# The first unit of two passes gathered three stores early, its late rows added by matrix products

**Profile.** How to read it: one execution, slowest core, us unless ns; L and a number is a source line. 1 busy time by engine, 2 the same in 40 slices (tenths; PEclk the granted TensorE clock), 3 DMA queues, 4 the chain that set the end, 5 groups by cost and what they waited for, 6 DMA issues and landing times.

```text
span 7308.5 us, 86680 instructions
## 1 busy us (share of the span) xinstructions
PE 3966.5 (54%) x21983; PEld 3694.1 (51%) x21983; DVE 3729.8 (51%) x9515; ACT 2918.3 (40%) x5691; POOL 4431.0 (61%) x4701
## 2 busy tenths in 40 slices
PE   4444444444444355555555555555666666666666
PEld 3444444444444344444444444445666666666666
DVE  3333333333333444444444444445777777777777
ACT  2222222222222144444444444444555555555555
POOL 4666666666666466666666666645666666666663
PEclk6555555555555555555555555555555555555555
DMA  5322222222222122222222222222222222222221
GB/s 118 62 52 52 52 52 52 52 51 52 52 54 53 39 53 55 54 54 54 54 55 58 54 56 55 55 53 66 74 74 74 74 74 74 74 74 74 76 74 49
DMA packets 329059, 444.74 MB, mean 61 GB/s; under 512 B 138906, under 2 KB 230454, under 8 KB 328400
## 3 DMA queue, kind: packets, MB, share of 16 engines
q0 software_dynamic: 150112, 217.85, 16.2%
q10 hardware_dynamic: 25824, 132.87, 5.8%
q1 hardware_dynamic: 153040, 93.06, 5.1%
HBM read 407.90 MB, written 39.55 MB: 61 GB/s over the span
## 4 chain that ended last, share of the span: by engine, by line
another core or an unknown queue 37%; DVE 26%; issue 22%; ACT 11%; PE 2%; DVEq 1%; ACTq 1%; DMA 0%; POOL 0%; SPq 0%; POOLq 0%
DVE most L1343 4%; DVE psum L1338 3%; DVE share L1403 3%; ACT away L1719 3%; ACT L1752 2%; ACT L1756 2%; DVE psum L1631 2%; DVE psum L1621 2%; DVE near L1617 2%; DVE prob L1569 2%; DVE mix L1423 1%; ACT hot_t L1721 1%; DVE parts L1383 1%; DVE hot L1587 1%
## 5 line engine op out<-in xcount | busy, mean ns | idle before, releaser
L1086 POOL DMA_INDIRECT rows<-tab,idx_now x4653 | 4392.6, 944 | 2792.9 <-issue 1406.4
L1393 DVE TENSOR_SCALAR share_prev<-psum,prev_all 128x4 f32<-128x4 f32 x258 | 57.1, 221 | 2273.4 <-remote 2266.6
L2224 PE MATMUL psum<-own,hot_t 112*128 112x64 f32 x3126 | 698.4, 422 | 877.5 <-DVE mix L1575 753.9
L2129 PE MATMUL psum<-share,rows 128*65 128x132 f32 (+10 forms) x6240 | 1174.0, 380 | 0.0
L2224 PEld LDWEIGHTS psum<-own,hot_t 112*128 112x128 f32 x3126 | 676.6, 331 | 904.0 <-issue 652.0
L2129 PEld LDWEIGHTS psum<-share,rows 128*65 128x65 f32 x6240 | 1090.2, 223 | 5.5
L1788 ACT ACTIVATE sums<-psum 65x448 f32<-65x448 f32 x260 | 140.4, 540 | 2072.9 <-remote 2065.2
L2156 PE MATMUL psum<-w_next,turned 65*112 65x72 f32 x262 | 83.5, 421 | 1117.1 <-ACT turned L1792 1117.1
L2240 PE MATMUL psum<-hot,prob 128*128 128x112 f32 x3120 | 667.7, 407 | 32.0 <-issue 32.0
L2240 PEld LDWEIGHTS psum<-hot,prob 128*128 128x128 f32 x3120 | 647.5, 318 | 32.2 <-issue 31.7
L2156 PEld LDWEIGHTS psum<-w_next,turned 65*112 65x112 f32 x262 | 58.1, 282 | 1140.0 <-ACT turned L1792 961.8
(11 more groups left out here) (253 smaller groups left out, 6542.7 us busy)
## 6 DMA issues: line engine op xcount, KB each, us to landing
rel_t<-rel_row ACTq DMA_DIRECT2D x128, 672.0 KB
rows<-tab,idx_now POOLq DMA_INDIRECT x4653
rel_t<-rel_runs ACTq DMA_DIRECT2D x64, 672.0 KB
own<-tab SPq DMA_DIRECT2D x262, 63.0 KB
cut<-cut_row SPq DMA_DIRECT2D x130, 120.2 KB
tab<-row SPq DMA_DIRECT2D x131, 112.0 KB
tab<-row SPq DMA_DIRECT2D x131, 63.0 KB
own<-tab SPq DMA_DIRECT2D x131, 56.0 KB
```

What stands on the lines that cost most here:

```text
L1086: nc.gpsimd.indirect_dma_start(rows_of[p][:, G * c.s + j, 0:D] if raw else rows_of[p][:, G * c.s + j, :], None, x if raw else halves[p], b ...
L2129: done = nc.tensor.matmul(summed[:, :, LO[j]:HI[j]], rows_g[:, at + j, 0:D + 1], of[:, j, :, 0:SUBS[j]], start=not opened, stop=j == chunk ...
L2224: done = nc.tensor.matmul(added3[:, j, :], hot_t[k][:, P * j:P * j + P], own3[c.s][:, 0:D], start=True, stop=True)
```

**Timings so far.**

| what | value |
|---|---|
| time, median of 3 runs | 7310.52 us (7308.57 to 7311.05) |
| the profiled execution's own time | 7310.31 us |
| its span in the profile | 7308.5 us |
| PE, busy | 3966.5 us (54%) |
| DVE, busy | 3729.8 us (51%) |
| ACT, busy | 2918.3 us (40%) |
| POOL, busy | 4431.0 us (61%) |
| indirect DMAs issued by POOL (L1086) | 4653, 944 ns of POOL each |
| chain of waits, largest share | another core or an unknown queue, 37% |

**Reference program.**

```python
xw = (x @ W).reshape(n, H, D)                      # H = 4, D = 64
logits = leaky_relu(a_src[src] + a_dst[dst], 0.2)  # a_src, a_dst: einsum of xw with att_src, att_dst
ex = exp(logits - segment_max(logits, dst)[dst])
alpha = ex / (segment_sum(ex, dst)[dst] + 1e-16)
gat = segment_sum(xw[src] * alpha[..., None], dst).mean(axis=1) + bias
...
h = relu(gat1(x) + x @ lW1 + lb1)
x = layernorm(x + gat2(h) + h @ lW2 + lb2)
ef = concat([x[src], x[dst]])
att = relu(ef @ W_lin.T + b_lin)
alpha = softmax of att over the edges of one dst
x = layernorm(x + segment_sum(alpha * ef, dst) @ W_out.T + b_out)
```

**Modification.** Indices of unit 0 of the second and third pass that point at nodes from the start of unit 128 on are replaced by the index of a row of zeros, and the 12 gathers of this unit wait for all stores but the last three; the gathers of unit 1 wait for all stores, as those of unit 0 did. The last unit's rows lie in a buffer of their own, so that the rows of the last three units stay in place. ScalarE makes for each of these three units a matrix of ones (112 nodes by 1,536 edges) in the last ten units of a pass. TensorE multiplies them with the rows (3 times 12 products of 112 x 128 by 72 or 128 columns, f32) after the last row is done, and VectorE adds the result to the gathered rows ahead of all else that uses them. VectorE's copies of all indices for the third pass (runs_of_edges) move ahead of the split of the first units' own rows.

```diff
+    LATE = 3
+    NOWHERE = 2 * NT - 1
+    ZEROED = (P + LATE * W) // 4
+    assert 4 * ZEROED == P + LATE * W and ZEROED <= P
...
+        src_wide = prob3[0][0:W, :, :].rearrange("p c d -> p (c d)").bitcast(I32)
+        fix_away = prob3[1][0:W, :, :].rearrange("p c d -> p (c d)")
+        fix_banks = ((psum[:, 512:512 + 7 * HALF], bank_s[:, 0:5 * HALF]),
+                     (psum[:, 512:1024], bank_s[:, 0:512], bank_h[:, 0:512]))
+        fix_chunks = ((0, 7, G), (0, 4, 8, G))
+
+        def row_of(c):
+            return row_end if c.at_least(NU - 1) else row[c.k]
+
+        def row3_of(c):
+            return row3_end if c.at_least(NU - 1) else row3[c.k]
...
-            for t in range(3):
-                sp.dma_start(tab[t][N:NT, :], zeros[0:NT - N, 0:tab[t].shape[1]]).then_inc(table1_out, 16)
+            sp.dma_start(tab[0][N:NT, :], zeros[0:NT - N, 0:2 * HALF]).then_inc(fills_out, 16)
+            for t in (1, 2):
+                w = tab[t].shape[1]
+                sp.dma_start(tab[t][NT - 4 * ZEROED:NT, :].rearrange("(p r) c -> p r c", r=4),
+                             zeros[0:ZEROED, 0:w].unsqueeze(1).to_broadcast([ZEROED, 4, w])).then_inc(fills_out, 16)
...
-                        sp.dma_start(end_i[:, :], bass.AP(dst.tensor, (FULL - 1) * UE, [[0, P], [UE, 2]])).then_inc(end_in, 16)
+                        sp.dma_start(end_i[:, :], bass.AP(dst.tensor, (NU - LATE) * UE, [[0, P], [UE, LATE]])).then_inc(end_in, 16)
+                        sp.dma_start(src_wide, src[0:UE].partition_broadcast(W)).then_inc(end_in, 16)
...
-                if p > 0:
-                    pool.wait_ge(row_stored, 32 * NU * p)
                 for c in units(pool):
                     n = NU * p + c.u
+                    if p > 0 and c.below(2):
+                        pool.wait_ge(row_stored, 32 * (NU * p if c.at_least(1) else NU * p - LATE))
+                        pool.sem_inc(go, 1)
...
+            def early_indices(p, table, done):
+
+                nc.vector.tensor_copy(idx_f[:, p - 1, :], table[:, 0, :]).then_inc(prep_step, 1)
+                dve.wait_ge(prep_step, done + 1)
+                nc.vector.tensor_scalar(idx_far[:, p - 1, :], idx_f[:, p - 1, :], fix_two[:, 0:1], float(NOWHERE),
+                                        ALU.is_ge, ALU.mult).then_inc(prep_step, 1)
+                dve.wait_ge(prep_step, done + 2)
+                nc.vector.tensor_tensor(idx_early[:, p - 1, :], idx_f[:, p - 1, :], idx_far[:, p - 1, :], ALU.max).then_inc(idx_made, 1)
+
+            def late_nodes():
+
+                dve.wait_ge(end_in, 32)
+                nc.vector.tensor_copy(end_f[:, :], end_i[:, :]).then_inc(prep_step, 1)
+                dve.wait_ge(prep_step, 64)
+                nc.vector.tensor_scalar(end_row[:, :], end_f[:, :], row_no[:, 0:1], None, ALU.add).then_inc(prep_step, 1)
+                nc.vector.tensor_scalar(fix_two[:, :], end_f[:, 0:1], 2.0, None, ALU.mult).then_inc(prep_step, 1)
+                dve.wait_ge(prep_step, 66)
+                nc.vector.tensor_tensor(fix_far[:, :], end_row[:, 0:LATE - 1], end_f[:, 1:LATE], ALU.is_ge).then_inc(prep_step, 1)
+                nc.vector.tensor_copy(fix_row[:, LATE - 1:LATE], end_row[:, LATE - 1:LATE]).then_inc(prep_step, 1)
+                dve.wait_ge(prep_step, 68)
+                nc.vector.scalar_tensor_tensor(out=fix_row[:, 0:LATE - 1], in0=fix_far[:, :], scalar=4.0 * OUTSIDE,
+                                               in1=end_row[:, 0:LATE - 1], op0=ALU.mult, op1=ALU.add).then_inc(prep_step, 1)
+                dve.wait_ge(prep_step, 69)
+                nc.vector.tensor_scalar(fix_bias[:, :], fix_row[:, :], -1.0, None, ALU.mult).then_inc(prep_step, 1)
+                nc.vector.tensor_copy(end_at[:, :], fix_row[:, LATE - 2:LATE]).then_inc(prep_step, 1)
+                dve.wait_ge(idx_made, 4)
+                early_indices(1, idx_all, 71)
+                nc.vector.memset(row_end[:, OW:HALF], 0.0).then_inc(prep_step, 1)
+                nc.vector.memset(row_end[:, HALF + D:HALF + D + 1], 1.0).then_inc(prep_step, 1)
+                nc.vector.memset(row_end[:, HALF + GW:2 * HALF], 0.0).then_inc(prep_step, 1)
+
+            def add_late(p):
+
+                rows_0 = rows_of[p]
+                dve.wait_ge(first_in[0], first_landed(p, unit(0)))
+                dve.wait_ge(rows_in[0], rest_landed(p, unit(0)))
+                dve.wait_ge(fix_made, p)
+                for bank, j0, j1 in zip(fix_banks[p - 1], fix_chunks[p - 1], fix_chunks[p - 1][1:]):
+                    nc.vector.tensor_tensor(rows_0[:, j0:j1, :], rows_0[:, j0:j1, :],
+                                            bank.rearrange("p (j c) -> p j c", j=j1 - j0), ALU.add).then_inc(fixed, 1)
 
             nc.vector.memset(sums_last, 0.0).then_inc(cleared, 1)
             for p in range(2):
+                if p == 1:
+                    runs_of_edges()
+                    dve.wait_ge(runs_made, 2 * RUNS * RUNS + 3)
+                    early_indices(2, idx_run, 76)
+                    add_late(p)
                 for u in range(2):
...
+                    if p == 0 and c.at_least(NU - 11) and c.below(NU - 10):
+                        late_nodes()
...
             one_hots3(unit(0))
+            add_late(2)
+            dve.wait_ge(fixed, 5)
             turn_begins(unit(0))
...
+            def stage_early(p):
+                act.wait_ge(idx_made, 4 + p)
+                nc.scalar.activation(idx_now[:, 0, :], idx_early[:, p - 1, :], ACT.Copy).then_inc(idx_staged, 1)
+
+            def late_one_hots(p, w):
+
+                done = 2 * (LATE * p + w)
+                if p == 0 and w == 0:
+                    act.wait_ge(end_in, 32)
+                    act.wait_ge(prep_step, 73)
+                else:
+                    act.wait_ge(fix_ready, done)
+                if p == 1 and w == 0:
+                    act.wait_ge(fix_made, 1)
+                edges = src_wide if p == 0 else src_wide.rearrange("k (i j a) -> k j i a", i=RUNS, a=QUAD)
+                nc.scalar.activation(fix_away if p == 0 else fix_away.rearrange("k (j i a) -> k j i a", i=RUNS, a=QUAD),
+                                     edges, ACT.Abs, bias=fix_bias[0:W, w:w + 1]).then_inc(fix_ready, 1)
+                act.wait_ge(fix_ready, done + 1)
+                nc.scalar.activation(fix_hot[:, w, :], fix_away, ACT.Relu, bias=ones[0:W, 0:1], scale=-1.0).then_inc(fix_ready, 1)
...
+                    act.wait_ge(fixed, 2)
...
+                    for w in range(LATE):
+                        if c.at_least(NU - 10 + 2 * w) and c.below(NU - 9 + 2 * w):
+                            late_one_hots(p, w)
                 a, b, c, d = [unit(u) for u in range(TAIL, NU)]
+                stage_early(p + 1)
...
+            def late_rows(p):
+
+                n = NU * (p + 1)
+                pe.wait_ge(fix_ready, 2 * LATE * (p + 1))
+                pe.wait_ge(sums_kept, n)
+                pe.wait_ge(row_kept_v, n)
+                pe.wait_ge(row_kept_a, n)
+                for w in range(LATE):
+                    c = unit(NU - LATE + w)
+                    late = row_of(c)[:, HALF:2 * HALF] if p == 0 else row3_of(c)[:, 2 * D:4 * D]
+                    for bank, j0, j1 in zip(fix_banks[p], fix_chunks[p], fix_chunks[p][1:]):
+                        at = bank.rearrange("p (j c) -> p j c", j=j1 - j0)
+                        for j in range(j0, j1):
+                            done = nc.tensor.matmul(at[:, j - j0, :], fix_hot[:, w, P * j:P * j + P], late, start=w == 0 and j == j0, stop=w == LATE - 1,
+                                                    skip_group_check=True)
+                done.then_inc(fix_made, 1)
+
             for p in range(2):
+                if p == 1:
+                    pe.wait_ge(fixed, 2)
...
                 extend_row(p, d)
+                late_rows(p)
```

More of the change, by code:

```diff
@@ L200, in build @@
         low_i = sb("low_i", [1, NU + 1], I32)
-        end_i = sb("end_i", [P, 2], I32)
-        end_f = sb("end_f", [P, 2])
+        end_i = sb("end_i", [P, LATE], I32)
+        end_f = sb("end_f", [P, LATE])
         end_at = sb("end_at", [P, 2], I32)
-        end_row = sb("end_row", [P, 2])
-        end_far = sb("end_far", [P, 1])
+        end_row = sb("end_row", [P, LATE])
+        fix_far = sb("fix_far", [P, LATE - 1])
+        fix_row = sb("fix_row", [P, LATE])
+        fix_bias = sb("fix_bias", [P, LATE])
+        fix_two = sb("fix_two", [P, 1])
+        idx_f = sb("idx_f", [P, 2, G])
+        idx_far = sb("idx_far", [P, 2, G])
+        idx_early = sb("idx_early", [P, 2, G], I32)
         pad_i = sb("pad_i", [P, 11], I32)
@@ L227, in build @@
         row = [sb(f"row{k}", [W, 2 * HALF]) for k in range(2)]
+        row_end = sb("row_end", [W, 2 * HALF])
         stat = [sb(f"stat{k}", [W, 6]) for k in range(2)]
@@ L293, in build @@
         row3 = [sb_late(f"row3{k}", [W, 4 * D]) for k in range(2)]
+        row3_end = sb_late("row3_end", [W, 4 * D])
         rel_run = sb_late("rel_run", [P, NU, G])
```

(51 more changed lines are left out.)

**Outcome.** Change in run time: +0.3%.

The changed kernel takes 7327.26 us (median of 19 runs, 7319.89 to 7372.35), the kernel before 7310.78 us (20 runs, 7307.78 to 7314.69). The ratio is 1.003 with a 95% interval of 1.0019 to 1.0041, so it is slower by about 16 us. Three of the 19 runs took 7361.78 to 7372.35 us and the others 7333 us at most; I have no explanation for the three.

What follows compares the result with a forecast made beforehand. GpSimd's gathers were taken to bound the kernel where the change acts. Per boundary -15 + 8 + 1 us was given as -6 to -7 us, for both -13 us: 7297 us, range 7275 to 7319 us.

Steps and rivals of the forecast that it cites:

- The strongest way to the other side: In the burst, the last 20 late products crawl at 2.5 us each; unit 0 starts 50 us later: 7325 us.
- The burst is shorter by 15 us at each boundary: At each pass boundary, 12 gathers leave GpSimd's run behind the last store: 15 us less, 30 us in all.
- Unit 0 loses 8 us at each boundary to the late products: On TensorE, unit 0 is behind when the gathers end, losing some 8 us of its roughly 12 us of work.
- Some 60 products run at full pace and then crawl, for want of fetched instructions: On TensorE during GpSimd's run of gathers, fetched instructions run out after some 60 products; late products use up that stock.
- The early gathers hold up the last units by 1 to 2 us at each boundary: At the end of a pass, unit 0's 12 gathers overlap the last units and may delay them 1 to 2 us.
- VectorE's additions and ScalarE's matrices fall mostly into waits: VectorE's two additions and ScalarE's six matrices mostly fill waiting time; no cost was put in the sum.
- The sum for a boundary: Per boundary, -15 + 8 + 1 us, given as -6 to -7 us; for both -13 us.

**Why the prediction was wrong.**

I forecast 7297 us, a gain of 13 us; the kernel lost 16 us (7327.26 against 7310.78 us), outside the range of 7275 to 7319 us. The strongest way to the other side that I named was that the late products themselves crawl and unit 0 starts some 50 us later, past the burst's end, with 7325 us. The late products did come through slowly, and VectorE waited 54 and 56 us for their result, but it came 3 and 20 us ahead of the burst's end. That 7325 us is so near is in part luck: it puts some 42 us on the products (estimate: 7325 less 7310.5, plus the 30 us saved, less 2 us for the passes' ends), where they cost 23 to 29 us and the longer ends 16.7 us.

**The main cause.** The change puts TensorE's work and GpSimd's gathers side by side at two places where they had been apart: the late products (which add the rows of the last three units to those of unit 0) run in the burst (the gathers that GpSimd issues in a row once the last store has landed, 72 before and 60 now), and the 12 early gathers run beside the last units. During a run of gathers TensorE's results come late. With early gathers and without the late products the kernel was 10.8 us faster than before; with both it was 12.3 us slower on another chip; with the products alone 32.3 us slower, and with neither 3.5 us. The products thus cost 23.1 us beside early gathers and 28.8 us without, each good to 10 to 14 us (estimate), and turn a gain into a loss. The early gathers, for their part, gave back only half of the 30 us: they lengthened the ends of the passes by 16.7 us. The forecast had 16 us for the first of these terms and 2 us for the second; of the 25 us between the forecast of -13 us and the measured +12.3 us, about 7 are in the first, 15 in the second and 3.5 in what was put at nothing.

**The burst is shorter by 15 us at each boundary: right.** It took 74.9 and 74.6 us against 89.6 us twice. That is the 30 us from which the sum started.

**Unit 0 loses 8 us at each boundary to the late products: a loss, but too small, and not for the reason given.** I had the products run through at once and unit 0's own work crawl behind them. The forecast had 16 us for both boundaries; it was 23 to 29 us, and the result of the products itself was late. TensorE's 72 recorded products were through at 2482.4 us by their records, yet VectorE added their result 59 us later, at 2541.50 us, and GpSimd was idle behind the burst for 23.0 and 29.4 us instead of 13.2 and 16.1 us. Without the products these idle times were 13.3 and 17.0 us. When the burst was held back until the products were done, VectorE waited 0 and 8.7 us for them instead of 54 and 56 us, and the kernel took the time of before (ratio 0.9998): what was saved on the burst's length went into its later start. How late that result is does not set the loss by itself: in three profiles with the products it came 3, 14 and 26 us ahead of the end of the first boundary's burst, and GpSimd was idle behind it for 22.99, 22.85 and 23.22 us. VectorE's first scan of unit 0 came 9 to 10 us after the last gather in all three (2554.08 us behind 2544.35 us in the changed kernel's first profile), so what follows the addition was held up, too.

**Some 60 products run at full pace and then crawl, for want of fetched instructions: not shown, and partly wrong.** I took recorded starts at full pace for work done. The 72 late products all start at full pace and still come through slowly. That fetching limits TensorE is not supported either. In the kernel before, from 4922 to 4972 us, just where its products had been seen to come one every 2 to 3 us, the list of DMA queues holds gathers alone (first line); from 2482 to 2542 us of the changed kernel it holds the gathers and three other packets, none of instructions:

```profile
q0 software_dynamic: 1282, 2.62, 20.5%
...
q0 software_dynamic: 1547, 1.78, 18.4%
q10 hardware_dynamic: 3, 0.01, 0.1%
```

By the Trainium skill (Runtime: NRT & Kernel Launch, "Instruction fetch mechanics") instructions come in blocks of 16 KiB, and TensorE's memory for them holds 2,048. That is far more than the 60 products, or 120 instructions with their weight loads, that I had in mind. The block size agrees with the page of the profile for one of its two instruction queues (queue 8: 0.57 MB in 35 packets, 16 KB each) and not for the other (queue 14: 0.40 MB in 49 packets, 8 KB each); how many TensorE holds, no run here shows. What the runs do show is that it matters how many of the products fall into the burst. The last 24 alone, of which half start ahead of the burst, were free: the kernel then took 7219.50 us against 7219.12 us with none, both on one chip. With 72, most of them in the burst, the result came 58 to 75 us behind the first start in the changed kernel's first profile, and 51 to 66 us in two others.

**The early gathers hold up the last units by 1 to 2 us at each boundary: wrong, and the larger miss.** I looked for a stretch where GpSimd had nothing to do, and not at what the others did in it. Without early gathers (and without the products, which start only when the last row is done) the last store comes 54.0 and 67.8 us after the start of the last steady group of gathers, with them 63.6 and 74.9 us. That is 16.7 us where the sum had 2 us, and more than half of the 30 us. TensorE's list of waits shows it for 4832 to 4893 us of the changed kernel (us in total, times, longest); before the change no wait on "issue" stands in that list for the end of this pass:

```profile
PE psum L2254 <- issue: 4.5, 1, 4.5
...
PE psum L2242 <- issue: 2.8, 1, 2.8
PE psum L2236 <- issue: 2.3, 1, 2.3
```

The granted clock of TensorE explains little of it: in the last 15 us ahead of the first boundary's last stores it was 0.61 beside the early gathers and 0.68 without them, and TensorE was busy for only 6.3 us of the former.

**VectorE's additions and ScalarE's matrices fall mostly into waits: right as far as it shows.** With neither the early gathers nor the products and additions, but with the matrices, the preparation and the moved copies, the kernel was 3.5 us over before, with an interval of the ratio that holds 1 (0.9996 to 1.0015). The additions take 1.1 and 1.9 us, and not in a wait, for unit 0's work follows them; but with the additions and only 24 products the kernel was as fast as with none.

With the measured sizes the sum is -30 + 16.7 + 23.1 + 3.5 = +13.3 us, where the changed kernel measured +12.3 us beside these runs and +16.5 us on the first chip. The 23.1 us come from that same +12.3 us; what the sum tests is the rest, -9.8 us against the measured -10.8 us. The sum for a boundary was slightly off in itself as well: -15 + 8 + 1 to 2 is -6 to -5 us, not -6 to -7 us.

**What stays open.** Why a run of gathers holds TensorE back is not settled. The runs show that it does, that it takes hold after some microseconds, and that the late products' result does not wait for the burst's end: with a burst of 90 us it came 26 us ahead of it. Whether the products start when the records say so and finish late, or only the signal of their end is late, is not shown. The starts speak for slow work: the 24 products that follow the 72 at the second boundary start over 25.5 us (4900.54 to 4926.00 us), 1.06 us each, near the 0.80 us each at which the 72 came through (57.6 us). Why the last units slow down beside only 12 gathers is open as well.

**What to carry to other kernels.**

Before work is moved into a stretch where its own engine is idle, look at what the other engines do in that stretch, and at how they fared under the same kind of work elsewhere: here the trace before already showed TensorE's products one every 2 to 3 us and VectorE idle for 55 us during a burst, and both halves of the change ran into that. A fix-up that must come first in a pass costs its delay, not its busy time; it belongs ahead of the burst, or must be cut down to what gets through before it. Read an engine's progress from who uses its result, not from its recorded starts and ends.

**What the runs showed that I had not expected.**

- During a burst the results of 72 recorded products of 0.1 to 0.2 us each came 47 and 59 us after their recorded end (4899.7 to 4947.1 us and 2482.4 to 2541.5 us), and at once with the burst held back. 24 of them, half ahead of the burst, came at full speed.
- Gathers of 12 chunks in 15 us, issued beside the last units of a pass, made the end of the pass 7 to 10 us longer.
- Without an early start, the late products' result came 26 us ahead of the end of the burst and nothing was won by it: GpSimd's idle time behind the burst was 23.22 us, as with the result 3 us (22.99 us) and 14 us (22.85 us) ahead of the end.
